# Extra identity products on TensorE ahead of attention scores and of two expert tiles

### What is the reference?

```python
x = x + layernorm(mamba(layernorm(x)))        # selective scan, 16 states, 256 channels
x = x + layernorm(ffn(x))

def ffn(x):                                   # attention runs over the first axis, length 8
    y = layer_norm(x + mha(x, Wqkv, bqkv, Wo, bo), g1, be1)      # 4 heads of 32
    idx = argmax(y @ Wg.T)                                      # one of 8 experts per row
    moe = relu(y @ W1[idx] + b1[idx]) @ W2[idx] + b2[idx]       # 128 -> 512 -> 128
    return layer_norm(y + moe, g2, be2)
```

### Which lines change?

Ahead of `scores(j)`, for groups 2 to 12, TensorE multiplies the 128 x 128 identity with itself four times, into a part of bank `a2` that it shares with the ranks. From group 5 on, these products wait for the first row ids of group `j - 5`. Ahead of `hidden(t)`, for tiles 0 and 28, TensorE makes six such products into the bank that `hidden(t)` then overwrites. No result of these products is read.

```diff
+        def spin(j):
+
+            if j >= 5:
+                pe.wait_ge(S["row_ids"], 5 * (j - 5) + 1)
+            for _ in range(4):
+                pe.matmul(a2[:, 3 * P:4 * P], ident[:, :], ident[:, :], start=True, stop=True)
+
         def scores(j):
+            if 2 <= j <= EARLY_GROUPS + 3:
+                spin(j)
             if j == 0:
                 pe.wait_ge(S["masks_made"], 2)
...
                 pe.wait_ge(R["lx_ready"], GROUPS)
             if t >= 2:
                 pe.wait_ge(S["hidden_ready"], t - 1)
+            if t in (0, EARLY_TILES):
+                for _ in range(6):
+                    pe.matmul(ps_h[t % 2][:, 0:P], ident[:, :], ident[:, :], start=True, stop=True)
             pe.wait_ge(S[f"w1_loaded{t % W1_RING}"], 16 * (t // W1_RING + 2))
             pe.wait_ge(S["yT_copied"], t + 1)
```

### Where does the old version spend its time?

How to read it: one execution, slowest core, us unless ns; L and a number is a source line. 1 busy time by engine, 2 the same in 40 slices (tenths; PEclk the granted TensorE clock), 3 DMA queues, 4 the chain that set the end, 5 groups by cost and what they waited for, 6 DMA issues and landing times. The chain is left out here.

```text
span 1175.3 us, 25832 instructions
## 1 busy us (share of the span) xinstructions
PE 1056.6 (90%) x8346; PEld 881.1 (75%) x8346; DVE 1031.7 (88%) x1971; ACT 1008.2 (86%) x2143; POOL 898.1 (76%) x648
## 2 busy tenths in 40 slices
PE   7798989899999999999999999878888877999990
PEld 3577877778878788788887887867565555999990
DVE  6699999899999999999999999998579988677773
ACT  3979899899999999999999999986479995678882
POOL 2588898889999999899899998988326666445455
PEclk9899999999999999999999999999899998999995
DMA  5543343333434434334333333342376656787640
GB/s 164 169 127 116 95 136 102 111 107 99 127 100 119 126 93 124 94 119 126 99 119 114 99 106 100 112 144 82 95 171 164 163 153 185 267 248 237 229 162 26
DMA packets 154914, 156.57 MB, mean 133 GB/s; under 512 B 47232, under 2 KB 101250, under 8 KB 154782
## 3 DMA queue, kind: packets, MB, share of 16 engines
q1 hardware_dynamic: 149438, 142.30, 40.8%
q0 software_dynamic: 5344, 12.63, 3.0%
HBM read 111.42 MB, written 23.20 MB: 115 GB/s over the span
## 5 line engine op out<-in xcount | busy, mean ns | idle before, releaser
L1180 POOL TENSOR_TENSOR cm<-rows_or_blocks 128x1024 f32<-128x1024 f32 x256 | 603.9, 2369 | 83.8 <-DVE rows_or_blocks L994 77.7
L994 DVE TENSOR_TENSOR_SCAN rows_or_blocks<-abuf,hstate,bank_pair 128x512 f32<-128x512 f32 x512 | 612.2, 1260 | 23.4 <-PE bank_pair L523 7.7
L546 PE MATMUL bank_pair<-ident,cm 128*128 128x128 f32 x2048 | 252.6, 273 | 1.2 <-POOL cm L1180 1.2
L546 PEld LDWEIGHTS bank_pair<-ident,cm 128*128 128x128 f32 x2048 | 229.2, 141 | 2.7 <-POOL cm L1180 2.2
L790 ACT ACTIVATE abuf<-delta,aneg 128x512 f32<-128x512 f32 x256 | 166.6, 713 | 8.2 <-DVE rows_or_blocks L994 8.2
L790 ACT ACTIVATE abuf<-xg_or_delta,aneg 128x512 f32<-128x512 f32 x256 | 167.0, 714 | 6.8 <-DVE rows_or_blocks L994 6.0
L526 PE MATMUL bank_pair<-ident,ub 128*128 128x128 f32 x1024 | 141.5, 277 | 32.6 <-DVE rows_or_blocks L994 20.5
L526 PEld LDWEIGHTS bank_pair<-ident,ub 128*128 128x128 f32 x1024 | 115.3, 142 | 62.1 <-issue 29.4
L441 PE MATMUL bank_pair<-xnT,rows_or_blocks 128*128 128x512 f32 x256 | 124.6, 603 | 3.7 <-ACT vs_or_uT L780 2.0
L2457 POOL DMA_INDIRECT out<-res,tokens x71 | 73.4, 1034 | 65.8 <-DVE res L2428 45.2
L801 ACT ACTIVATE ub<-vs_or_uT,bT 128x256 f32<-128x256 f32 x256 | 108.7, 498 | 0.2
(11 more groups left out here) (301 smaller groups left out, 1956.0 us busy)
## 6 DMA issues: line engine op xcount, KB each, us to landing
rows_or_blocks<-c_rows SPq DMA_DIRECT2D x256, 256.0 KB, 3.2
w_of_tile<-w SPq DMA_DIRECT2D x71, 256.0 KB
rows_or_blocks<-routed SPq DMA_DIRECT2D x71, 128.5 KB
xres<-in_x SPq DMA_DIRECT2D x24, 256.0 KB, 3.9
xT_and_rstd<-in_xt SPq DMA_DIRECT2D x16, 257.5 KB, 3.7
x_rows<-x1t SPq DMA_DIRECT2D x16, 256.0 KB, 3.6
xg_or_delta<-x_rows SPq DMA_DIRECT2D x16, 256.0 KB
v_rows<-vs_or_uT SPq DMA_DIRECT2D x16, 256.0 KB
```

Of the source, the lines that this page charges most:

```text
L546: mm = pe.matmul(ps_y[j // 2][:, (j % 2 * CH + c) * P:(j % 2 * CH + c + 1) * P], cm[:, n % CM_RING, c, j * P:(j + 1) * P], ident[:, :], is ...
L994: dve.tensor_tensor_scan(hbuf[:, n % RING, c, :], abuf[:, n % RING, c, :], ps_bx[n % 2 * CH + c][:, :], hstate[:, bass.ds(g * (NST * CH) + ...
L1180: pool.tensor_tensor(cm[:, n % CM_RING, :, :], hbuf[:, n % RING, :, :], c, ALU.mult).then_inc(s_cm, 1)
```

### How fast was the old version?

| quantity | value |
|---|---|
| time, median of 3 | 1178.61 us |
| time of the profiled execution | 1177.05 us |
| its span | 1175.3 us |
| TensorE busy | 1056.6 us (90%) |
| VectorE busy | 1031.7 us (88%) |
| ScalarE busy | 1008.2 us (86%) |
| GpSimd busy | 898.1 us (76%) |
| mean granted TensorE clock of the core | 0.975 |

### Faster or slower?

New time over old: 1.0027, so close to no change.

| | kernel before | with the change |
|---|---|---|
| time, median of 20 runs each | 1178.37 us | 1181.18 us |
| range | 1174.17 to 1181.22 us | 1179.28 to 1183.24 us |
| ratio to before, 95% interval | | 1.0027 (1.0018 to 1.0035) |
| span of the profiled execution | 1175.3 us | 1177.6 us |
| TensorE busy | 1056.6 us | 1068.2 us |

The kernel became 2.8 us slower (0.27%). TensorE got 112 more instructions, although only 44 products stand ahead of the scores (11 groups by 4) and 12 at the tiles (2 by 6): each product is two matrix instructions. The other engines have the same work.

A forecast was written before the change was run, and what follows sets the result against it. VectorE was taken to bound the steady attention groups, TensorE's path group 2, tile 0 and tile 28. The terms summed to +2.6 us, of which later waits may absorb some 0.7 us, giving 1180.5 us, range 1176.3 to 1184 us.

The forecast's parts named there:

- tile 28: Expert tile where TensorE is busy for the whole stretch at full clock: six products cost 0.7 us.
- steady groups: Attention groups bound by VectorE: four products (0.60 us) fit TensorE's 0.85 us idle gap ahead of the scores, costing nothing.
- group 4: Attention group whose gap ahead of the scores is shorter than its products: +0.3 us.
- how the clock enters at group 2: Ahead of group 2's scores, at half clock: products take about 0.9 us, earlier clock rise returns about 0.4, net +0.5 us.
- no clock to win in the steady groups: Clock in these attention groups already full; no half-clock stretch until near 992 us, after the last group with products.
- the price of a product: Four products, taken as the same shape as four transposes ahead of the scores, take 0.60 us with the last one's drain.
- tile 0: First expert tile, half clock: six products take about 1.4 us; if the clock rises slightly earlier, +1.1 us remain.
- later waits: Waits after the products may absorb some 0.7 us of the +2.6 us sum.
- A gain through the clock: Both half-clock stretches gone: 2 us attention, 3 us first tiles back, less 1 us: 1174.5 us; over 0.3% faster: chance 0.14.

### Why was the prediction right, and where two of its terms were not?

The prediction was 1180.5 us with 1176.3 to 1184 us as the range, and most likely no difference of over 0.3%. From the 1178.61 us that it started from, that is +1.9 us. Measured were 1181.18 us against 1178.37 us before, +2.8 us or 0.27%.

**The main cause.** The products are plain time on TensorE at places where nothing else is waited for, and each costs there what it takes at full clock. Each float32 product is two matrix instructions of 0.111 us at full clock. The six at tile 28 cost 1.35 us: that tile's first layer starts 3.36 us after the one before it, where it was 2.01 us, in a stretch in which TensorE had no idle time. The products in attention cost 1.41 us: 0.96 us at group 2, 0.22 us at group 3, and 0.2 us in all later groups together. That makes 2.76 us of the measured 2.8 us (interval 2.1 to 4.1 us). With 24 products at tile 28 alone, the kernel took 5.1 us more (3.1 to 7.0), and its trace shows 5.35 us at that tile.

**Right: where the cost would be and where it would not.** The prediction said that the steady groups are bound by VectorE, that their products fit into TensorE's gap, and that only group 4 has too short a gap. With the products of groups 3 to 12 alone the kernel stayed at 1.0004 (0.9991 to 1.0017) of before, and the 12 group starts from group 3 to group 15 took 118.51 us in place of 118.31, although each of the ten groups gave TensorE 0.98 us of products. Group 4 is the exception that the prediction named. Its rows before the change, then with it:

```profile
871.93 0.60 PE L1476 MATMUL bank_pair<-ident,xn_or_u 128*128 128x128 f32 x4
872.68 0.37 PE L1501 MATMUL bank_pair<-mask_r,mask_l 4*128 4x512 bf16 x1 [0.15 <-DVE logits_unscaled L1841]
```

```profile
870.44 0.60 PE L1476 MATMUL bank_pair<-ident,xn_or_u 128*128 128x128 f32 x4
870.88 1.06 PE L1499 MATMUL bank_pair<-ident 128*128 128x128 f32 x8
871.87 0.39 PE L1510 MATMUL bank_pair<-mask_r,mask_l 4*128 4x512 bf16 x1
```

From the transposes (L1476) to the scores (L1501, with the change L1510) it is 1.43 us in place of 0.75 us. From the scores of group 3 to those of group 4 it is 9.95 us in place of 9.47 us, +0.48 us, and the groups from 4 to 15 take 0.26 us of it back. In the profile with the change, the chain of work that ended last passes through the products of groups 2 and 4 and not through those of groups 3 and 5.

**Right: how the clock enters at group 2.** The prediction said that the products run at half clock there and that some of their time comes back, because the clock then rises earlier relative to the scores. The rows before the change, then with it, from the first projection ahead of group 2's scores (L1490) to the one behind them (L1481):

```profile
849.89 1.19 PE L1490 MATMUL bank_pair<-w_qkv,xT_or_softplus 128*128 128x136 f32 x8 [1.87 <-ACT rows_or_blocks L1703]
...
853.86 1.43 PE L1506 MATMUL bank_pair<-rows_or_blocks,qT_or_xc 128*32 128x128 f32 x32
855.22 1.13 PE L1481 MATMUL bank_pair<-xT_or_softplus,w_qkv 128*128 128x512 f32 x2
```

```profile
847.42 1.19 PE L1490 MATMUL bank_pair<-w_qkv,xT_or_softplus 128*128 128x136 f32 x8 [1.88 <-ACT rows_or_blocks L1712]
...
850.95 1.52 PE L1499 MATMUL bank_pair<-ident 128*128 128x128 f32 x8
...
852.71 1.08 PE L1515 MATMUL bank_pair<-rows_or_blocks,qT_or_xc 128*32 128x128 f32 x32
853.73 1.12 PE L1481 MATMUL bank_pair<-xT_or_softplus,w_qkv 128*128 128x512 f32 x2
```

The scores (L1506, with the change L1515) take 1.08 us in place of 1.43 us. The whole stretch takes 6.31 us in place of 5.33 us. So the products took 1.45 us where they lie, 0.47 us came back, and 0.98 us stayed, which is what they take at full clock.

**Right: no clock to win in the steady groups.** The prediction read full clock in these groups already. In the window from 860 to 980 us the granted clock is 1.00 in both kernels (columns: length, busy time of TensorE, its weight loads, VectorE, ScalarE and GpSimd with instructions, clock, DMA share, GB/s); before comes first, then the change:

```profile
860.00:980.00 120.00, 98.88 (x1237) 71.03 (x1238) 105.77 (x524) 105.60 (x227) 70.69 (x99) 1.00 0.61 155
```

```profile
860.00:980.00 120.00, 106.57 (x1310) 79.26 (x1307) 106.70 (x527) 105.29 (x226) 71.39 (x100) 1.00 0.58 149
```

TensorE is busy for 106.57 in place of 98.88 us, and the clock is what it was. A half-clock stretch at group 2 was there too with the change, and most of the products lay in it. The Trainium skill says in "TensorE: Matmul & The Clock Gate", Part 1, that the throttled clock is the default and that activity releases it. The trace agrees in that the clock falls behind idle time and rises once TensorE has been busy: in the kernel before it was 0.50 from 852 to 854 us, behind 1.87 us of idle time that ended at 849.89 us, and 1.00 from 856 us on. But products placed behind the idle time, as at group 2, only took the place of real work in the half-clock stretch, and the real work behind them came later by 0.98 us.

**Wrong in size: the price of a product.** The step was that four products take as long as four transposes, 0.60 us with the last one's end. They are eight instructions, and take 0.98 us from their first start to the scores. At tile 28 the step gave 0.7 us, measured are 1.35 us. At group 2 it gave 0.5 us net, measured are 0.96 us. At group 4 it gave 0.3 us, measured are 0.48 us, of which later groups take back 0.26 us; group 3, which was to cost nothing, cost 0.22 us. In the later steady groups the longer products still fit: at group 7 the scores start 1.42 us behind the start of the transposes, where it was 1.45 us. With every product made as a transpose, which is one instruction, tile 28 cost 0.65 us and groups 1 to 3 0.48 us, half of it, as the prediction had reckoned. The rows of the kernel before had the right price: the first layer of a tile, four products in the code, stands there with x8 and 1.92 us at half clock. At tile 0 the prediction took these eight instructions for eight products, and so got 1.4 us for its six; they took 2.55 us with the change. The Trainium skill says in "FP8 and Floating Point Precision", TensorE Precision Notes, that a true float32 product goes through the array in four passes. The trace shows two instructions for each product and one for a transpose; how many passes each makes it does not show.

**Wrong in size: tile 0.** The step was six products at half clock, with 1.1 us left of them as the clock would rise slightly earlier relative to the real work, and later waits that might take up 0.7 us. With the products of tiles 0 and 28 alone, the kernel took 0.6 us more (-0.5 to +1.7), and 1.34 us of it belong to tile 28. So tile 0 cost nothing measurable (-1.8 to +0.3 us). In the trace with the change its products took 2.55 us, yet the scores of group 15 and tile 20 were 62.40 us apart, within the 60.55 to 65.27 us of the kernels without them: there, waits for loads come and go by some microseconds from one execution to another, and TensorE is not what the stretch waits for all the time. With 24 products at tile 0, some 5.4 us of them, the kernel took 4.6 us more (2.8 to 6.3), so the slack is small. A gain through the clock does not show: from 984 to 1012 us the mean granted clock is 0.88 in both kernels. Part of the scatter in this stretch is the clock further on. From 1036 to 1060 us its mean is 0.93 in three of the eight executions and 1.00 in the others. All three are kernels without products at tile 0 (groups 2 to 12 alone, groups 3 to 12 alone, tile 28 alone), but the kernel before, which has none either, stood at 1.00; one execution of each does not tell whether the products have to do with it.

The two errors went opposite ways: the products on the path cost 2.76 us where the prediction had 1.5 us, and tile 0 with its later waits cost nothing measurable where it had 0.4 us. That the forecast of +1.9 us came out 0.9 us from the measured +2.8 us is partly luck, and so is that 0.27% (interval 0.18 to 0.35%) lies just within the 0.3% that it had called most likely. What stays open is how the slack at the first tiles is made up, and whether the cost at tile 0 is slightly below zero or slightly above.

### What carries over to other kernels?

Filler work on an engine is free only inside a gap that is longer than the filler, so count its instructions in the trace (a float32 product was two here, a transpose one), price the same call where it already occurs, and measure both gap and filler from start to start: an idle gap of 0.85 us took in 0.98 us of products without delay. No run here shows filler that pays through the clock: in a stretch that is at full clock anyway it cost what it took beyond the gap, and placed behind the fall of the clock, at group 2, it cost its length at full clock. For effects of one or two microseconds, distances between starts within a stage that repeats to 0.1 us tell what total times with 3 us of scatter can't.

### What did the runs show of the hardware?

- A float32 product of 128 x 128 by 128 x 128 takes two matrix instructions of 0.111 us each at full clock (48 instructions in 5.35 us) and of about 0.21 us at half clock (12 instructions from 993.84 to 996.39 us); a transpose of the same size is one instruction, at the same pace.
- Where the clock falls at the first tiles differs from one execution to the next. With the change it was at half from 992 to 996 us, with 2.09 us of idle time ahead of tile 0. With products at tile 0 alone it was full throughout the 48 instructions at 994.70 us, although 1.72 us of idle time stood ahead of the tile; there it had been at half earlier (0.70 from 988 to 992 us). The same idle time can end either way: ahead of tile 19 TensorE was idle for 2.21 us both with the products of groups 3 to 12 alone, where the clock was 0.71 from 1040 to 1044 us, and with those of tiles 0 and 28 alone, where it was 1.00.
- At group 2 of the kernel before, the clock fell while TensorE was busy again: it stayed full from 842 to 850 us, through 1.87 us of idle time that ended at 849.89 us, and was 0.80 from 850 to 852 us and 0.50 from 852 to 854 us.
- From 860 to 980 us TensorE had idle gaps of up to 1.53 us in the kernel before, most of them between 0.6 and 1.2 us, and the clock stayed full with and without the products.
